# A graph layer whose SyncE transfers are merged and whose fetched rows are spread anew

### What does this kernel compute?

```python
# 12500 nodes x 160 channels, 412500 edges sorted by dst
h = relu(layernorm(x))
l = linear(h)                                   # per node, 64 scalars + 32 vectors of 3
w = relu(edge_attr_10 @ W_fc1 / sqrt(10)) * sqrt(2) @ W_fc2 / 10   # 192 weights per edge
y0, y1 = l0[src], l1[src]                       # gather: one row of 160 floats per edge
m0 = w0 * y0 * e0
m1 = (w1 * y0)[:, :, None] * e1[:, None, :]
m2 = (w2 * e0)[:, :, None] * y1
m3 = w3 * einsum('eud,ed->eu', y1, e1) / sqrt(3)
s  = segment_sum([m0, m1, m2, m3], dst)         # scatter: sums of edges per node
out = x + linear(h) + 0.5 * linear2(s)
```

### What was edited?

A block's window sums come in 4 loads instead of 9: edge partition p now holds 4 neighbouring rows, and the three loads of vector parts take 96, 128 and 160 columns instead of 64 and 32. The placing matmuls read the parts they need out of these wider rows: three matmuls of 160, 192 and 96 columns for each of 4 chunks, instead of one of 448. Two groups' sums go out in one store, up to the last 16 groups, from 4 buffers (was 3), so a block whose last group is odd-numbered is loaded one group later. Edge attributes come for 4 groups at once. SyncE fetches the rows of 14 groups, 32 addresses per load of registers (was 9 and 16), ScalarE those of 11 (was 10); the groups are spread evenly.

```diff
-NROW = 9
-RB = 16
-NACT = 10
+NROW = 14
+RB = 32
+NACT = 11
...
 def load_tiles(j):
...
-            every = B[...].rearrange("(c p x) -> p c x", p=128, x=8 * C)
+            every = B[...].rearrange("(p c x) -> p c x", p=128, x=8 * C)
             SP.dma_start(Z[:, j % 2, :, 0:C], every[:, :, 0:C]).then_inc(s_z[j % 2], 16)
-            for c in range(NCH):
...
-                SP.dma_start(z[:, C:C + 192].rearrange("p (k c) -> p k c", k=3), r[:, 1:4, C:C + 64]
-                             ).then_inc(s_z[j % 2], 16)
-                SP.dma_start(z[:, C + 192:448].rearrange("p (k c) -> p k c", k=3),
-                             d.rearrange("p (k c) -> p k c", k=3)[:, :, 0:32]).then_inc(s_z[j % 2], 16)
+            for k in range(3):
+                o, n = (k + 1) * 2 * C + C, 96 + 32 * k
+                SP.dma_start(Z[:, j % 2, :, C + 128 * k:C + 128 * k + n], every[:, :, o:o + n]).then_inc(s_z[j % 2], 16)
...
 def place(j, g):
...
-            for c in range(NCH):
-                m = PE.matmul(bank[7][:, 0:448], D[:, j % 2, c, :], Z[:, j % 2, c, :], ...)
+            for to, o, k, pitch, n in ((0, 0, 1, 1, 160), (160, 160, 3, 128, 64), (352, 224, 3, 160, 32)):
+                for c in range(NCH):
+                    z = Z[:, j % 2, c, o:o + k * n] if k == 1 else wide(Z[:, j % 2, c, :], o, k, pitch, n)
+                    m = PE.matmul(bank[7][:, to:to + k * n], D[:, j % 2, c, :], z, ...)
...
 def store(g):
+                if g < NSP and g % 2 == 0:
+                    return
...
                 SP.wait_ge(s_e, g + 1)
...
-                SP.dma_start(B[g ...], E[:, g % 3, :]).then_inc(s_out[g % 2], 16)
+                SP.dma_start(B[h ...].rearrange("(q p c) -> p q c", q=n, c=2 * C),
+                             E[:, h % 4:h % 4 + n, :]).then_inc(s_out[k % 2], 16)
...
-                for j in at(g, 0):
+                for j in [j for d in range(2) for j in at(g, d) if fits(ready[j]) == g]:
                     stored(g)
                     load_tiles(j)
                 store(g)
-                if g % 2:
-                    load_ea(g // 2 + 4)
+                if g % 4 == 1:
+                    load_ea(g // 4 + 2)
```

More of the change, by code:

```diff
@@ L54, in raws, with apart @@
     return [(free[i * len(free) // n], free[i * len(free) // n] + 6) for i in range(n)]
+def apart(wanted, taken, ng):
+    out = []
+    for g in wanted:
+        near = sorted(range(max(g - 12, 12), min(g + 13, ng - 1)), key=lambda h: (abs(h - g), h))
+        out += [h for h in near if all(abs(h - k) >= 4 for k in list(taken) + out)][:1]
+    return out
 def single(n_nodes, n_edges):
@@ L60, in single @@
     raw = [g for k, g in raws(n_nodes, n_edges)]
-    n = min(NROW, len(raw))
-    some = [raw[(i + 1) * len(raw) // n - 1] + 15 for i in range(n)] if n else []
-    return [g for g in some if g < ng - 1]
+    return apart([(2 * i + 2) * (ng - 16) // (2 * NROW) for i in range(NROW)], raw, ng) if raw else []
 def single_act(n_nodes, n_edges):
@@ L69, in single_act, with side_by_side @@
     raw = [g for k, g in raws(n_nodes, n_edges)]
[L70 to L73, removed]
+    taken = raw + single(n_nodes, n_edges)
+    return apart([(2 * i + 2) * (ng - 16) // (2 * NACT + 1) for i in range(NACT)], taken, ng) if raw else []
+def side_by_side(n_nodes, n_edges):
+    nt, ng = plan(n_nodes, n_edges)
+    ready = due(n_nodes, n_edges)
+    return (ready[-1] >= ng and reach(n_nodes, n_edges)[-1] == G * ng and ng - 5 <= ready[-2] <= ng - 3
+            and ready[-3] + 5 <= ng - 3)
 def build(nc, a, n_nodes, n_edges):
@@ L140, in build @@
         iota = sb("iota", [128, 128])
-        step8 = sb("step8", [128, 1])
+        step8 = sb("step8", [128, NCH + 1])
         bl = sb("bl", [128, 704])
-        w1s = sb("w1s", [48, 100])
+        w1s = sb("w1s", [112, 100])
         w2 = sb("w2", [100, 192])
@@ L171, in build @@
         bas = R[:, NG * G:2 * NG * G].bitcast(i32).rearrange("p (g t) -> p g t", t=G)
-        ea = sb("ea", [48, 3, GE])
+        ea = sb("ea", [112, 2, GE])
         e4 = sb("e4", [128, 2, EC, G, 4])
         hs = sb("hs", [100, 4, GE])
-        E = sb("E", [128, 3, 2 * C])
-        NZ = 2 * NCH * 448
+        E = sb("E", [128, 4, 2 * C])
+        ZP = 576
+        NZ = 2 * NCH * ZP
         ZD = sb("ZD", [128, NZ + 2 * NCH * 128])
@@ L495, in main_weights @@
             V.wait_ge(s_b, 48)
-            V.tensor_scalar(pos[:, :, :], pos[:, :, :].bitcast(i32), step8[:, 0:1], None, ALU.add).then_inc(s_pos, 1)
+            last = 1 if side_by_side(n_nodes, n_edges) else 0
+            for c in range(NCH):
+                m = V.tensor_scalar(pos[:, 0:NT - last, c], pos[:, 0:NT - last, c].bitcast(i32), step8[:, c:c + 1], None,
+                                    ALU.add)
+            if last:
+                m = V.tensor_scalar(pos[:, NT - 1, :], pos[:, NT - 1, :].bitcast(i32), step8[:, NCH:NCH + 1], None,
+                                    ALU.add)
+            m.then_inc(s_pos, 1)
         stats(0)
@@ L571, in build @@
         L = NT - 1
-        PAIR = ready[L] >= NG and ends[L] == G * NG and NG - 5 <= ready[L - 1] <= NG - 3 and ready[L - 2] + 5 <= NG - 3
+        PAIR = side_by_side(n_nodes, n_edges)
+        NSP = max(NG - 16, 0) // 2 * 2
         lead = [max(ready[L - 2] + 4, -(-(ends[L] - SPAN + 16 * (c + 1)) // G)) for c in range(NCH)]
@@ L605, in place_chunk @@
                 PE.wait_ge(s_D, L + 1)
-            m = PE.matmul(bank[0][:, 0:448], D[:, L % 2, c, :], Z[:, L % 2, c, :], start=c == 0, stop=c == NCH - 1)
+            m = PE.matmul(bank[0][:, 0:448], D[:, L % 2, c, :], Z[:, L % 2, c, 0:448], start=c == 0, stop=c == NCH - 1)
             if c == NCH - 1:
@@ L618, in load_tiles @@
             r0 = (ends[j] - SPAN if ends[j] > SPAN else 0) * WIN
-            every = B[r0 * 8 * C:(r0 + 128 * NCH) * 8 * C].rearrange("(c p x) -> p c x", p=128, x=8 * C)
+            every = B[r0 * 8 * C:(r0 + 128 * NCH) * 8 * C].rearrange("(p c x) -> p c x", p=128, x=8 * C)
             SP.dma_start(Z[:, j % 2, :, 0:C], every[:, :, 0:C]).then_inc(s_z[j % 2], 16)
-            for c in range(NCH):
[L622 to L625, removed]
-                SP.dma_start(z[:, C:C + 192].rearrange("p (k c) -> p k c", k=3), r[:, 1:4, C:C + 64]
-                             ).then_inc(s_z[j % 2], 16)
-                SP.dma_start(z[:, C + 192:448].rearrange("p (k c) -> p k c", k=3),
-                             d.rearrange("p (k c) -> p k c", k=3)[:, :, 0:32]).then_inc(s_z[j % 2], 16)
+            for k in range(3):
+                o, n = (k + 1) * 2 * C + C, 96 + 32 * k
+                SP.dma_start(Z[:, j % 2, :, C + 128 * k:C + 128 * k + n], every[:, :, o:o + n]).then_inc(s_z[j % 2], 16)
         def load_nodes(j):
@@ L653, in places, with wide @@
             m.then_inc(s_D, 1)
+        def wide(z, o, k, pitch, n):
+            if pitch == 128:
+                return z[:, o:o + k * pitch].rearrange("p (k c) -> p k c", c=pitch)[:, :, 0:n]
+            return z[:, o + n - pitch:o + n + (k - 1) * pitch].rearrange("p (k c) -> p k c", c=pitch)[:, :, pitch - n:pitch]
         def place(j, g):
@@ L658, in place @@
                 PE.wait_ge(s_ro, 5 * n)
-            PE.wait_ge(s_z[j % 2], 16 * (2 * NCH + 1) * (j // 2 + 1))
+            PE.wait_ge(s_z[j % 2], 64 * (j // 2 + 1))
             PE.wait_ge(s_D, j + 1)
@@ L662, in place @@
                 PE.wait_ge(s_res, j)
-            for c in range(NCH):
-                m = PE.matmul(bank[7][:, 0:448], D[:, j % 2, c, :], Z[:, j % 2, c, :], start=c == 0, stop=c == NCH - 1)
+            for to, o, k, pitch, n in ((0, 0, 1, 1, 160), (160, 160, 3, 128, 64), (352, 224, 3, 160, 32)):
+                for c in range(NCH):
+                    z = Z[:, j % 2, c, o:o + k * n] if k == 1 else wide(Z[:, j % 2, c, :], o, k, pitch, n)
+                    m = PE.matmul(bank[7][:, to:to + k * n], D[:, j % 2, c, :], z, start=c == 0, stop=c == NCH - 1,
+                                  skip_group_check=True)
             m.then_inc(s_pl, 1)
@@ L756, in last_pair @@
             for b in range(2):
-                AC.wait_ge(s_out[b], 16 * ((NG - b + 1) // 2))
+                AC.wait_ge(s_out[b], 16 * ((NSP // 2 + NG - NSP - b + 1) // 2))
             load_chunk(AC, NCH - 1, 2)
@@ L787, in build @@
         with nc.If(way == 0):
-            s_ea = [sem(f"s_ea{b}") for b in range(3)]
+            s_ea = [sem(f"s_ea{b}") for b in range(2)]
             s_e4 = [sem(f"s_e4{b}") for b in range(2)]
@@ L833, in raw_at, with stores @@
                 return [r for r, (k, h) in enumerate(RAW) if k + d == g]
+            def stores(n):
+                return (min(n, NSP) + 1) // 2 + max(n - NSP, 0)
             table_there()
@@ L848, in build, with load_ea @@
                         ).then_inc(s_y[g % NB][u], 16)
-            def load_ea(p):
-                if 2 * p >= NG:
+            def load_ea(q):
+                if 4 * q >= NG:
                     return
-                if p >= 3:
-                    SP.wait_ge(s_h, p - 2)
```

(57 more changed lines are left out.)

### What does the profiler show before the change?

How to read it: one execution, slowest core, us unless ns; L and a number is a source line. 1 busy time by engine, 2 the same in 40 slices (tenths; PEclk the granted TensorE clock), 3 DMA queues, 4 the chain that set the end, 5 groups by cost and what they waited for, 6 DMA issues and landing times.

```text
span 5367.1 us, 77504 instructions
## 1 busy us (share of the span) xinstructions
PE 3813.9 (71%) x17464; PEld 2242.5 (42%) x17464; DVE 1999.7 (37%) x7426; ACT 1070.7 (20%) x2487; POOL 2978.3 (55%) x3151
## 2 busy tenths in 40 slices
PE   4576767767777776677767777776766767777777
PEld 3343444434444444344444444443434444444444
DVE  4333333333333333333333433333333333333433
ACT  3211212111211112122111212211121111212222
POOL 5555555545555555555555555555545555555654
PEclk7667777667777777777777767767677677767778
DMA  7443434343434434344434343443333434444444
GB/s 229 112 108 99 111 101 107 101 104 104 111 103 108 113 103 104 101 104 104 103 103 111 104 113 102 112 103 100 100 103 101 104 99 104 106 107 111 110 111 106
DMA packets 736220, 582.35 MB, mean 109 GB/s; under 512 B 399802, under 2 KB 659918, under 8 KB 735374
## 3 DMA queue, kind: packets, MB, share of 16 engines
q1 hardware_dynamic: 571872, 309.23, 20.5%
q0 software_dynamic: 151056, 258.05, 19.9%
q10 hardware_dynamic: 12830, 10.05, 0.7%
HBM read 421.90 MB, written 155.04 MB: 107 GB/s over the span
## 4 chain that ended last, share of the span: by engine, by line
another core or an unknown queue 29%; PE 27%; issue 15%; DVE 11%; ACTq 10%; SPq 4%; ACT 3%; DMA 1%; DVEq 0%
PE bank L1165 10%; ACTq L1014 8%; PE bank L664 6%; DVE R L1086 5%; PE bank L1178 4%; DVE R L1083 4%; PE bank L1155 3%; SPq L903 3%; PE bank L707 2%; ACTq L1011 2%; ACT hs L949 1%; ACT E L955 1%; DVE ZD L649 1%; DVE bank L1064 0%
## 5 line engine op out<-in xcount | busy, mean ns | idle before, releaser
L845 POOL DMA_INDIRECT R<-l_table,src x3063 | 2896.3, 946 | 2281.8 <-DVE R L1086 1469.7
L1165 PE MATMUL bank<-w,hs 100*128 100x192 f32 x6446 | 1689.4, 414 | 716.1 <-DVE R L1086 407.1
L1165 PEld LDWEIGHTS bank<-w,hs 100*128 100x128 f32 x6446 | 1400.2, 246 | 1150.6 <-issue 790.2
L1083 DVE TENSOR_TENSOR R<-bank,R 128x256 f32<-128x256 f32 x1574 | 657.9, 418 | 2926.4 <-remote 2006.5
L955 ACT ACTIVATE E<-bank 128x320 f32<-128x320 f32 x806 | 352.4, 437 | 3163.9 <-remote 1485.1
L1086 DVE TENSOR_TENSOR R<-bank,R 128x192 f32<-128x192 f32 x3148 | 961.1, 346 | 0.0
L1178 PE MATMUL bank<-R 128*32 128x320 f32 x6448 | 768.5, 553 | 59.5 <-issue 37.1
L664 PE MATMUL bank<-ZD 128*128 128x448 f32 x776 | 470.4, 769 | 184.2 <-issue 159.2
L1155 PE MATMUL bank<-ea,w1s 10*100 10x512 f32 x1612 | 564.1, 782 | 0.8 <-issue 0.8
L949 ACT ACTIVATE hs<-bank 100x512 f32<-100x512 f32 x806 | 436.9, 595 | 539.4 <-remote 336.4
L707 PE MATMUL bank<-pw,zt 128*128 128x160 f32 (+1 forms) x970 | 254.2, 437 | 259.2 <-ACT zt L701 166.7
(11 more groups left out here) (113 smaller groups left out, 982.9 us busy)
## 6 DMA issues: line engine op xcount, KB each, us to landing
s_tiles<-E SPq DMA_DIRECT2D x806, 160.0 KB
lone_act<-l_table ACTq DMA_DIRECT2D x5120, 0.6 KB
R<-l_table,src POOLq DMA_INDIRECT x3063
psc<-l_table SPq DMA_DIRECT2D x2560, 0.6 KB
ea<-in_ea_p SPq DMA_DIRECT2D x403, 96.0 KB
ZD<-s_tiles SPq DMA_DIRECT2D x392, 96.0 KB, 2.2
H<-l_table SPq DMA_DIRECT2D x2048, 0.6 KB
ZD<-s_tiles SPq DMA_DIRECT2D x97, 320.0 KB
```

Of the source, the lines that this page charges most:

```text
L845: PL.indirect_dma_start(out=Y[:, g % NB, t, :], out_offset=None, in_=T, in_offset=bass.IndirectOffsetOnAxis(ap=src[:, k:k + 1], axis=0),). ...
L1083: V.tensor_tensor(p[:, :, :, 0:64], w[:, :, 0:128].rearrange("p t (s c) -> p t s c", s=2), y[:, :, 0:64].unsqueeze(2).to_broadcast([128, n ...
L1165: m = PE.matmul(b[:, o * 192:(o + 1) * 192], hs[:, g % 4, t * 128:(t + 1) * 128], w2[:, :], start=True, stop=True, skip_group_check=True)
```

### What were the times without the change?

| | before |
|---|---|
| time, median of 3 | 5375.51 us (5374.15 to 5385.18) |
| the profiled execution | 5371.32 us, span 5367.1 us |
| PE busy | 3813.9 us, 71% |
| DVE busy | 1999.7 us, 37% |
| POOL busy | 2978.3 us, 55% |
| ACT busy | 1070.7 us, 20% |
| packets of the hardware queue q1 | 571872, 20.5% of 16 engines' span |
| packets of GpSimd's queue q0 | 151056, 19.9% |
| packets under 512 B, of all | 399802 of 736220 |
| mean granted TensorE clock | 0.73 |

### What did the forecast say?

The prediction took the stream of gathered rows to bound the kernel. From 5375 us it took 40 for fewer gathers and 15 for packets, and added 5 for what is not hidden: 5325 us, range 5240 to 5420 us.

### Did it help?

Change in run time: +10.7%.

The changed kernel takes 5961.03 us (median of 8 runs, 5940.11 to 5974.27); the kernel before took 5381.98 us beside it. The ratio is 1.1073, with a 95% interval from 1.1053 to 1.1093: it is 10.7% slower. The profiled execution has a span of 5947.8 us, where the one of before had 5367.1 us: 580.7 us to explain.

A forecast was written before the change was run, and what follows sets the result against it.

The forecast's parts named there:

- SyncE gets no fuller: SyncE's queue: nine rows take 4.0 us per group against 3.8, while fewer stores and loads save about 0.7 us.
- the rest is hidden: At blocks: most of 1.4 us longer placing and later loads hidden while gathers land; 5 us added for what is not.
- the transfers of the gathers set the pace: Between GpSimd and VectorE, both waiting: 3063 gathers share about 5170 us, 1.69 us each.
- 40 us from 24 gathers less: Gather stream: six groups of four gathers move to SyncE and ScalarE, saving 40 us at 1.69 us each.
- The packets: Block loads lose small packets of 256 and 128 bytes, letting gathers through a little faster: 15 us saved, a guess.
- The longer placing: TensorE's placing per block: 7.3 us in 24 short matmuls against 5.85 us in 8, 1.4 us more, mostly hidden.
- half the blocks' loads come one group later by the pairing: Block loads: half the blocks are loaded one group later, expected to be mostly hidden while gathers land.
- The way named as strongest to the slower side: VectorE does not catch up after blocks; longer placing stays on the path for all 97: 140 us, giving 5475 us.

The follow-up runs named there:

- the merges alone: The changed kernel with the old split of fetched rows (SyncE 9 groups, 16 addresses per load, ScalarE 10, old places): 5305.02 us, ratio 0.9972.

### Why was the prediction wrong?

The prediction was 5325 us, about one per cent faster; the kernel became 10.7% slower. The main cause of the outcome: SyncE issues DMAs one behind the other, the loads of a block's sums among them, and the rows of five more groups (2560 DMAs) fill its queue ahead of these loads. With 9 groups instead of 14 for SyncE, and every other part of the change kept, the kernel took 5296.07 us, 0.9966 of the kernel before; with 14 it took 5961.03 us, 1.1073. The added rows moved the issue of a block load from 2.5 to 11.5 us after the sums of the group behind the block's last one, TensorE's wait for it grew from 1.9 to 8.2 us, and the interval between two groups that holds this wait grew by 5.83 us, some 565 us for 97 blocks. That is nearly all of the 580.7 us by which the profiled execution grew.

- "SyncE gets no fuller", since the merges save as much as the added rows cost: this is the step that failed. It put a row at 0.55 us before and 0.45 us after, its share of an address load included. It took these from seven rows in 2.35 us and seven others in 5.80 us, and gave the difference of 3.5 us to one load of 16 addresses. In the trace that load takes 1.31 us; the rest is rows that come more slowly. A load of 16 addresses takes 0.94 us on average and one of 32 takes 1.96, so the 224 larger ones of the rows cost 440 us where the 288 smaller ones cost 272: larger loads save nothing. What makes rows slow is the stretch in which they fall: 0.33 us from row to row when GpSimd has issued no gather for 3 us, 1.2 to 1.4 us when it is at the fifth to seventh gather of an unbroken run. The mean is 0.67 us in the kernel before and 0.59 us after. With these, rows cost 4608 x 0.67 = 3090 us of SyncE before and 7168 x 0.59 = 4230 us after, 1140 us more, and the merges had given it about 300 us of room. The 2.35 us were a quick stretch, and the 5.80 us no exception: before the change, 45% of the steps from row to row took over 0.5 us.
- The counts in that step were off too. It went from 7 rows per group to 9, but 4608 and 7168 rows over 806 groups are 5.7 and 8.9. At its own prices that is 0.9 us more per group, against the 0.7 us it expected to save, so SyncE would have come out fuller already. That rows take 3.8 us per group before the change came near the measured 4.2 us (rows at 0.67 us and their address loads) by luck, as the count was too high and the price too low; after it they take 5.8 us, not 4.0. In the saving, it let three quarters of the attribute loads go; half go (403 issues before, 202 after). The 300 us of room are 0.37 us per group.
- That the rest is hidden, since up to six groups' gathers go on landing during a block: wrong as well. Nothing was left to land: in one block of the changed kernel's trace, traffic fell to 3 GB/s over the 3 us just behind the placing, and GpSimd issued nothing for 14.28 us, waiting for a buffer. This holds the reason why a late block load is not hidden. VectorE needs weights that TensorE makes behind the placing, so it frees no further buffer, and GpSimd cannot run on.
- That the transfers of the gathers set the pace, as VectorE stands 2006.5 us until one lands: this reading of "remote" was wrong. In all 286 such waits before its first product in the kernel before (2036.1 us over the whole execution), the product starts 0.02 us after TensorE's increment for the group's weights. In the 281 of them whose rows come by gathers, the last landing recorded for these lies 12.5 us or more before that start, 34 us in the median, and always before the idle time began. With this falls the ground for 40 us from 24 gathers less, at 1.69 us each. No run tests that term alone. With four gathers fewer (9 groups for SyncE, 11 for ScalarE) the kernel took 0.9966 of the kernel before, with none fewer (the merges alone) 0.9972, and the two intervals overlap.
- The packets: 15 us, a guess, for fewer small packets. They fell from 399802 to 136938 under 512 B, and all merges together were worth 0.28% (0.05 to 0.52), about 15 us of 5320. That the size was right is luck as far as is known: that it came from the packets isn't shown, since the same kernel also freed SyncE.
- The longer placing was put at 7.3 us per block for 24 matmuls, against 5.85 for 8. Over all blocks it took 5.1 us with SyncE at 9 groups and 4.9 us before: 0.2 us, not 1.4. In the changed kernel it took 5.6 us, but 8 matmuls took 5.4 us when the new split of rows was put into the kernel before, and when the old loads and placing were put back into the changed kernel. So most of the growth comes with the wait and not with the 24. In one block of that kernel's trace, TensorE had stood still for 6.95 us; the granted clock was 0.50 then, the level of 1.2 GHz, and still for over 3 us of the placing, and 1.00, that of 2.4 GHz, from about 2617 us on, some 1.5 us ahead of its end.
- That half the blocks' loads come one group later by the pairing: it was right in kind. With the merges alone, the loads that have to wait for a pair went out at 7.0 us and the others at -0.7 us after the sums of the group behind the block's last one, and the kernel was still 0.3% faster. With single stores put back into the changed kernel, nothing came back (5961.34 us).
- The way named as strongest to the slower side, a longer placing on the path of all blocks, was the right place with the wrong cause. It was priced at 140 us; the wait for the load that the placing needs cost four times as much. Its total of 5475 us is also 10 us over its own terms, 5325 and 140.

The profile had the warning. SyncE waited only 329.9 us for the sums that it stores, of 5367.1 us before the change, their stores went out 4.1 us late on average, and TensorE already waited 1.9 us per block for its load. The Trainium skill, in "Perfetto Trace Analysis", section "What 'DMA-bound' means", counts an issuing engine whose track is solid DMA slices as one of the limits a kernel can have; this trace agrees, with 260.1 us of waiting for these sums left in 5947.8 us after the change. The same section holds that large descriptors are what matters then. The runs here went the other way: with a tenth of the bytes per row the kernel took 1.1057 of the kernel before, and with five groups' rows fewer 0.9966. So it was the number of DMAs that cost, and not their bytes; larger ones were not run.

### What carries over to other kernels?

A queue that issues many small DMAs between a few urgent ones must be costed by its mean time per DMA over the whole execution, not by its fastest stretch, and the urgent ones by what stands ahead of them. Ask of every engine that shares the issuing how late its urgent transfers already go out: here the lag from the sums to their store and to the block load was in the trace before the change. When merging makes room on a queue, try it without new work first; here the room was worth 0.3%, and filling it cost 11%.

### What did the runs show of the hardware?

- SyncE's instructions come at two speeds. A row needs a register move and a DMA, and in quick stretches one such pair follows another in 0.32 us. Where rows come late, most of the steps from one of these instructions to the next are 0.70 us long. This goes with GpSimd's gathers, by the place of the row in an unbroken run of them (kernel before, mean us from row to row):

```
gathers so far in the run:  none in 3 us   1     2     3     4     5     6     7
us per row                  0.34           0.40  0.52  0.91  0.81  1.26  1.15  1.36
```

  After the eighth gather, with which most runs end, it is 0.59 us. What couples them isn't shown. The size of the rows is not it: rows of 64 bytes came every 0.58 us, full ones every 0.59 us. The Trainium skill says in "DMA: Bandwidth & Descriptors", section "Issuing engines are not separate DMA queues", that issuing from several engines saves only the sequencer's time, which is usually small beside the transfer. In this kernel it adds up: 7168 rows at 0.59 us fill 4230 of 5947.8 us of SyncE.
- TensorE's semaphore increments come late in the same stretches. In one block of the changed kernel, its weights ended by the modelled times at 2605.06 us, and their increment is recorded at 2608.90 us, 0.02 us ahead of VectorE's start:

```profile
2608.92 0.43 DVE L1121 TENSOR_TENSOR R<-bank,R 128x256 f32<-128x256 f32 x1 [7.97 <-remote]
```

  The trace of the kernel before holds 647 such increments for its 806 groups. They come a median of 0.01 us after the modelled end when no gather was issued for 3 us or when GpSimd is at the first or second of a run, and 7.0, 5.9, 4.5 and 3.7 us after it at the fourth to seventh; over all of them the median is 1.1 us. The profile puts such waits of VectorE to "remote". They had looked like waits for gathers, and this is what misled the prediction. As ends of matmuls are modelled, it stays open whether the increment or the matmul itself is late.
- Merging 9 DMAs into 4 shortened the issuing of a block load, from its first DMA to its last, from 4.3 to 2.0 us, but not the time to its last byte: 6.35 us before, 6.43 us after. With SyncE at 9 groups it was 5.9 us.
